# Self-attention's weighted sum as unsplit float32 matmuls on two column halves, with denominators summed on GpSimd

### Which function is being tuned?

```python
def _L0_attn_ref(x, wq, wk, wv, wo):
    N_HEADS, HEAD_DIM = 16, 64
    SCALE = HEAD_DIM ** (-0.5)
    xq = jnp.einsum('bsh,oh->bso', x, wq)
    xk = jnp.einsum('bsh,oh->bso', x, wk)
    xv = jnp.einsum('bsh,oh->bso', x, wv)
    xq = xq.reshape(bsz, N_HEADS, seqlen, HEAD_DIM)   # xk, xv alike
    scores = jnp.einsum('bhid,bhjd->bhij', xq, xk) * SCALE
    scores = jax.nn.softmax(scores, axis=-1)
    out = jnp.einsum('bhij,bhjd->bhid', scores, xv)
    out = out.reshape(bsz, seqlen, N_HEADS * HEAD_DIM)
    return jnp.einsum('bso,ho->bsh', out, wo)
x = x + _L0_attn_ref(_layernorm(x, axis=-1), wq, wk, wv, wo)
```

### What was edited?

Values and probabilities stay whole, in float32. The weighted sum of a group's four key blocks is issued in one go at the group's last step, in pairs of matmuls: even query chunks go to output partitions 0 to 63, odd ones to 64 to 127, 256 columns each. GpSimd adds the four blocks' probabilities in place of making low halves, and one pair of matmuls with ones sums them over the partitions. The maxima are turned and spread by four matmuls with a broadcast stationary operand, and written by one activation in place of four. The division works on 128 x 256 in place of 64 x 512, and its two parts now stand at the first step of the next group, around the maximum. The weights' columns are reordered on the host, even chunks first.

```diff
@@ -169,14 +171,14 @@
...
-    v_hi = sb("v_hi", [P, HG, KB, 2, DH], F32R)
-    v_lo = sb("v_lo", [P, HG, KB, VL], F32R)
-    probs = sb("probs", [P, 2, POS], F32)
-    p_hi, p_lo = sb("p_hi", [P, 4, POS], F32R), sb("p_lo", [P, 4, POS], F32R)
+    vals = sb("vals_self", [P, HG, KB, DH], F32)
+    probs = sb("probs", [P, PB, POS], F32)
+    p_sum = sb("p_sum", [P, 2, POS], F32)
+    ones = sb("ones", [P, DH], F32)
+    ident_r = sb("ident_r", [P, P], F32R)
     attn = sb("attn", [P, C // 2, PT], F32)
-    neg_max = sb("neg_max", [P, 4, KB], F32)
-    turned_and_inverse = sb("turned_and_inverse", [P, POS], F32)
-    turned, inv_sum = turned_and_inverse[0:DH, :], turned_and_inverse[DH:P, 0:POS // 32]
+    neg_max = sb("neg_max", [P, 4, KB], F32R)
+    turned, inv_sum = sb("turned", [P, HALF], F32), sb("inv_sum", [P, HALF // 32], F32)
     moments, rstd = sb("moments", [P, NT, 2], F32), sb("rstd", [P, 2, NT], F32)
...
@@ -265,31 +268,39 @@
...
-            def low_probs(m, ml):
-
-                pool.wait_ge(p_hi_ready, m + 1)
-                pool.tensor_tensor(p_lo[:, ml % 4], probs[:, ml % 2], p_hi[:, ml % 4].bitcast(F32),
-                                   ALU.subtract).then_inc(p_lo_ready, 1)
+            def sum_probs(m, g, ml):
+
+                b, total = ml % KB, p_sum[:, ml // KB % 2, :]
+                if b == 0:
+                    return
+                pool.wait_ge(p_ready, m + 1)
+                if b == 1:
+                    wait_for(pool, ov_full, g - 1)
+                    pool.tensor_tensor(total, probs[:, (ml - 1) % PB, :], probs[:, ml % PB, :], ALU.add).then_inc(sum_step, 1)
+                else:
+                    pool.wait_ge(sum_step, g * (KB - 2) + b - 1)
+                    pool.tensor_tensor(total, total, probs[:, ml % PB, :], ALU.add)\
+                        .then_inc(p_sum_ready if b == KB - 1 else sum_step, 1)
             def steps(part, slot, has_before, has_next):
                 for k in range(STEPS):
-                    if has_next or k + LAG_ST < STEPS:
-                        low_probs(part * STEPS + k + LAG_ST, k + LAG_ST)
+                    ahead = k + LAG_ST
+                    if has_next or ahead < STEPS:
+                        sum_probs(part * STEPS + ahead, part * HG + ahead // KB, ahead)
                     if k == 6 and has_next:
                         whole_tokens(part + 1)
             weights_low(pool, range(2, len(WEIGHT_PIECES)))
             whole_tokens(0)
...
@@ -308,40 +319,36 @@
...
-                    act.activation(v_hi[:, 2 * i:2 * i + 2, :, 0, :],
-                                   bank.rearrange("p (g b d) -> p g b d", g=2, b=KB),
-                                   ACT.Copy).then_inc(v_hi_ready, 1)
-
-            def exponentials(m, ml):
+                    wait_for(act, ov_full, part * HG + 2 * i + 2 if not isinstance(part, int) or part >= 0 else 0)
+                    act.activation(vals[:, 2 * i:2 * i + 2, :, :], bank.rearrange("p (g b d) -> p g b d", g=2, b=KB),
+                                   ACT.Copy).then_inc(v_ready, 1)
+
+            def exponentials(m, ml, g):
                 act.wait_ge(st_full, m + 1)
-                wait_for(act, p_lo_ready, m - 1)
-                act.activation(probs[:, ml % 2, :], st[:, ml % 2, :], ACT.Exp, scale=DH ** -0.5)
-                act.activation(p_hi[:, ml % 4, :], st[:, ml % 2, :], ACT.Exp, scale=DH ** -0.5).then_inc(p_hi_ready, 1)
+                wait_for(act, ov_full, g - 1)
+                act.activation(probs[:, ml % PB, :], st[:, ml % 2, :], ACT.Exp, scale=DH ** -0.5).then_inc(p_ready, 1)
             def steps(part, slot, has_before, has_next):
                 jobs = jobs_of(has_before, has_next)
                 for k in range(STEPS):
+                    if k % KB == 0 and (k > 0 or has_before) and (has_next or k // KB + 1 < HG):
+                        max_row(part * HG + k // KB + 1, k // KB + 1, slot)
                     if has_next or k + LAG_ST < STEPS:
-                        exponentials(part * STEPS + k + LAG_ST, k + LAG_ST)
+                        ahead = k + LAG_ST
+                        exponentials(part * STEPS + ahead, ahead, part * HG + ahead // KB)
                     if k % KB == 1 and (has_next or k + 2 * KB < STEPS):
                         ahead = k // KB + 2
                         high_keys(part * HG + ahead, ahead, part + ahead // HG, slot)
                     if k in jobs and jobs[k][0] != "wo":
                         act.wait_ge(job_full, jobs_before(part) + FIRST_JOBS.index(jobs[k]) + 1)
                         evacuate(jobs[k], 1 - slot, part)
-                    if k % KB == 2 and (has_next or k // KB + 2 < HG):
-                        ahead = k // KB + 2
-                        max_rows(part * HG + ahead, ahead, slot)
-
-            def max_rows(g, gl, slot):
+
+            def max_row(g, gl, slot):
                 act.wait_ge(max_turned, g + 1)
-                row = q_lo[slot if gl < HG else 1 - slot][0:KB, gl % HG].rearrange("p c t -> p (c t)")
-                for b in range(KB):
-                    last = act.activation(row[:, b * P:(b + 1) * P], ov[0:KB, (gl + 1) % 2, 0:P], ACT.Copy,
-                                          scale=ident[0:KB, b:b + 1])
-                last.then_inc(max_rows_ready, 1)
+                row = q_lo[slot if gl < HG else 1 - slot][0:1, gl % HG].rearrange("p c t -> p (c t)")
+                act.activation(row, ov[0:1, (gl + 1) % 2, :], ACT.Copy).then_inc(max_rows_ready, 1)
             def high_keys(g, gl, own_part, slot):
@@ -423,35 +423,37 @@
...
-
-                done = g * 2
                 dve.wait_ge(ov_full, g + 1)
                 wait_for(dve, attn_ready, g)
-                dve.transpose(turned, ov[DH:P, gl % 2, :]).then_inc(div_step, 1)
-                dve.wait_ge(div_step, done + 1)
-                dve.reciprocal(inv_sum, turned.rearrange("p (n r) -> p n r", r=32)[:, :, 0]).then_inc(div_step, 1)
+                dve.transpose(turned[:], ov[:, gl % 2, HALF:POS]).then_inc(div_step, 1)
+                dve.wait_ge(div_step, g * 2 + 1)
+                dve.reciprocal(inv_sum[:], turned[:].rearrange("p (n r) -> p n r", r=32)[:, :, 0]).then_inc(div_step, 1)
             def divide_last(g, gl):
+
                 dve.wait_ge(div_step, g * 2 + 2)
-                dve.transpose(turned, inv_sum.rearrange("p (n o) -> p n o", o=1).broadcast_to([DH, POS // 32, 32]))\
+                dve.transpose(turned[:], inv_sum[:].rearrange("p (n o) -> p n o", o=1).broadcast_to([P, HALF // 32, 32]))\
                    .then_inc(inv_ready, 1)
                 dve.wait_ge(inv_ready, g + 1)
-                for odd in range(2):
-                    view = lambda a: a.rearrange("p (c t) -> p c t", c=C)[:, odd::2, :]
-                    out = dve.tensor_tensor(attn[DH * odd:DH * odd + DH, :, gl * GT:(gl + 1) * GT],
-                                            view(ov[0:DH, gl % 2, :]), view(turned), ALU.mult)
-                out.then_inc(attn_ready, 1)
+                by_chunk = lambda a: a.rearrange("p (c t) -> p c t", c=C // 2)
+                dve.tensor_tensor(attn[:, :, gl * GT:(gl + 1) * GT], by_chunk(ov[:, gl % 2, 0:HALF]), by_chunk(turned[:]),
+                                  ALU.mult).then_inc(attn_ready, 1)
             def steps(part, slot, has_before, has_next):
                 jobs = jobs_of(has_before, has_next)
                 for k in range(STEPS):
                     if k == 0 and has_next:
                         tokens(part + 1)
+                    done = k // KB - 1
+                    if k % KB == 0 and (k > 0 or has_before):
+                        divide_first(part * HG + done, done % HG)
                     if has_next or k + LAG_SM < STEPS:
                         maximum(part * STEPS + k + LAG_SM, k + LAG_SM)
-                    if k % KB == KB - 1:
-                        divide_first(part * HG + k // KB, k // KB)
-                    if k in jobs:
+                    if k % KB == 0 and (k > 0 or has_before):
+                        if k == KB:
+                            wait_for(dve, wo_full, part)
+                        divide_last(part * HG + done, done % HG)
+                    if k in jobs and jobs[k][0] != "v":
                         rest(jobs[k], 1 - slot, part)
                     if not has_next and FIRST_MEANS <= k <= FIRST_MEANS + MEANS_EARLY:
@@ -464,21 +466,16 @@
...
-
-            dve.wait_ge(ones_ready, 5)
+
+            dve.wait_ge(ones_ready, 4)
             for job in FIRST_JOBS:
                 if job[0] != "v":
                     rest(job, 0, -1)
             for kind, i in START:
...
@@ -542,25 +539,28 @@
...
-
                 pe.wait_ge(max_ready, (g + 1) * KB)
-                pe.transpose(ov[0:KB, (gl + 1) % 2, 0:P], neg_max[:, gl % 4, :], ident[:]).then_inc(max_turned, 1)
-
-            def weighted(m, ml, g, has_next):
-
-                b, gl = ml % KB, ml // KB % HG
-                pe.wait_ge(p_hi_ready, m + 1)
```

(82 more changed lines are left out.)

### What did one profiled run look like?

One profiled execution on the slowest core, in us unless ns is written; L12 is line 12 of the kernel. 1 busy time (PEld: TensorE's weight loads), 2 busy tenths in 40 slices (PEclk: granted clock), 3 DMA queues, 4 the chain that ended last, 5 costly groups with the idle time before them and its releaser, 6 DMA issues. The chain is left out here.

```text
span 920.2 us, 15435 instructions
## 1 busy us (share of the span) xinstructions
PE 846.8 (92%) x4756; PEld 665.3 (72%) x4756; DVE 686.4 (75%) x1484; ACT 597.2 (65%) x1250; POOL 452.7 (49%) x368
## 2 busy tenths in 40 slices
PE   2899999999899999899999987689999489999998
PEld 2588687787587787687787765566656378888887
DVE  4879889799679799699799796756886665555554
ACT  3788888788678788688898785435445442323222
POOL 8156756656556656656666675527676140000000
PEclk9999999999899999999999999589999659999999
DMA  4000000000000000000000100900000000000000
GB/s 140 1 1 1 2 1 1 1 1 1 4 1 1 1 1 1 4 1 1 1 1 2 40 0 3 263 1 1 1 1 0 1 0 2 11 0 11 0 11 11
DMA packets 17725, 12.18 MB, mean 13 GB/s; under 512 B 9440, under 2 KB 16864, under 8 KB 17520
## 3 DMA queue, kind: packets, MB, share of 16 engines
q1 hardware_dynamic: 17648, 11.24, 4.3%
HBM read 10.19 MB, written 1.05 MB: 12 GB/s over the span
## 5 line engine op out<-in xcount | busy, mean ns | idle before, releaser
L279 POOL TENSOR_TENSOR p_lo<-probs,p_hi 128x512 fp32r<-128x512 f32 x256 | 330.3, 1291 | 207.9 <-ACT p_hi L320 205.3
L394 DVE TENSOR_REDUCE neg_max<-scores 128x1 f32<-128x512 f32 x256 | 174.1, 689 | 26.1 <-PE scores L540 19.7
L319 ACT ACTIVATE probs<-scoresT 128x512 f32<-128x512 f32 x256 | 151.3, 591 | 63.2 <-PE scoresT L578 61.3
L320 ACT ACTIVATE p_hi<-scoresT 128x512 fp32r<-128x512 f32 x256 | 151.0, 590 | 0.0
L558 PE MATMUL out_and_sum<-p_hi,v_hi 128*128 128x512 f32 x256 | 110.5, 432 | 16.0 <-ACT q_lo L342 9.8
L1205 ACT ACTIVATE gate<-g 128x512 f32<-128x512 f32 x72 | 42.9, 597 | 119.2 <-PE u L1326 119.2
L1280 DVE TENSOR_TENSOR hidden<-gate,u 128x512 f32<-128x512 f32 x72 | 49.3, 687 | 77.3 <-ACT gate L1205 77.1
L540 PE MATMUL scores<-qk 128*128 128x512 f32 x256 | 101.3, 397 | 3.2 <-DVE neg_max L394 1.6
L561 PE MATMUL out_and_sum<-p_lo,v_hi 128*128 128x512 f32 x256 | 101.7, 397 | 0.6 <-POOL p_lo L279 0.6
L559 PE MATMUL out_and_sum<-p_hi,v_lo 128*66 128x512 f32 x256 | 101.3, 396 | 0.0
L578 PE MATMUL scoresT<-q_lo,keys_ones 128*128 128x512 f32 x256 | 101.3, 396 | 0.0
(11 more groups left out here) (207 smaller groups left out, 1787.6 us busy)
## 6 DMA issues: line engine op xcount, KB each, us to landing
ctx_rep<-in_ctxT SPq DMA_DIRECT2D x4, 616.0 KB, 7.6
up<-in_up SPq DMA_DIRECT2D x2, 1024.0 KB, 6.9
x_res<-in_x SPq DMA_DIRECT2D x4, 256.0 KB, 3.7
down<-in_down SPq DMA_DIRECT2D x1, 1024.0 KB, 8.9
out<-x_res SPq DMA_DIRECT2D x4, 256.0 KB, 2.3
attn<-in_wqT SPq DMA_DIRECT2D x1, 512.0 KB, 5.2
attn<-in_wkT SPq DMA_DIRECT2D x1, 512.0 KB, 6.1
wvT<-in_wvT SPq DMA_DIRECT2D x1, 512.0 KB, 6.9
```

What stands on the lines that cost most here:

```text
L279: pool.tensor_tensor(p_lo[:, ml % 4], probs[:, ml % 2], p_hi[:, ml % 4].bitcast(F32), ALU.subtract).then_inc(p_lo_ready, 1)
L319: act.activation(probs[:, ml % 2, :], st[:, ml % 2, :], ACT.Exp, scale=DH ** -0.5)
L320: act.activation(p_hi[:, ml % 4, :], st[:, ml % 2, :], ACT.Exp, scale=DH ** -0.5).then_inc(p_hi_ready, 1)
L394: dve.tensor_reduce(neg_max[:, ml // KB % 4, ml % KB:ml % KB + 1], sc[:, ml % 2, :], AX.X, ALU.max, negate=True).then_inc(max_ready, 1)
```

### How long did it take before?

| what | value |
|---|---|
| median of 3 runs (lowest, highest) | 921.65 us (917.26, 925.66) |
| the profiled execution's span | 920.2 us |
| PE busy | 846.8 us, 92% |
| PEld busy | 665.3 us, 72% |
| DVE busy | 686.4 us, 75% |
| ACT busy | 597.2 us, 65% |
| POOL busy | 452.7 us, 49% |
| granted TensorE clock, mean | 0.959 |

### What did the forecast say?

The prediction took gapless TensorE as the bound before, and a closed loop through TensorE, ACT and VectorE in groups with projections after. It summed 921.65 - 6 (TensorE's work) + 29 (loop) to about 945 us, range 907 to 966.

### What happened to the run time?

Run time went up by 2.4%.

The changed kernel takes 944.03 us (median; 941.81 to 945.68) against 920.22 us for the kernel before in the same comparison: ratio 1.0245, 95% interval 1.0209 to 1.028. It is slower by 2.4%.

A forecast was written before the change was run, and what follows sets the result against it.

The forecast's parts named there:

- The two column halves run side by side: In TensorE's weighted sums: float32 matmuls on two halves overlap, about 0.45 us per round, five rounds about 2.45 us.
- TensorE's own work hardly changes: On TensorE: its work stays nearly equal, minus 0.1 us for each of 64 groups, about minus 6 us.
- The forecast's own two terms: TensorE's time per group: 2.74 us for three weighted matmuls of four steps before, 2.75 us for burst and spread after.
- The new order closes a loop of 9.5 us: Groups with projections: burst, projection, eviction, VectorE's queue, next projection; 9.5 against 8.45 us, 28 x 1.05 = plus 29 us.
- burst and spread: Loop term on TensorE: the gathered float32 matmuls and the four that spread the maxima, 2.75 us.
- VectorE's queue: Loop term on VectorE: low halves, first division part, maximum, second part, next low halves, 3.95 us.
- the next projection and scores: Loop term on TensorE after VectorE's last low halves: projection 0.7 us, then scores 0.7 us.
- Groups without projections of queries and keys stay within 0.2 us: Groups outside the 28 with projections: time per group within 0.2 us of before.
- The lighter work of ScalarE, GpSimd and VectorE does not end the time before: On the three engines beside TensorE: fewer exponentials, low values, transposes and products, none of which ends the time before.
- The 6 us: TensorE's own saving, minus 0.1 us for each of 64 groups, about minus 6 us in the sum.
- The forecast's rival: Banks and step lags absorb the burst, TensorE stays gapless: 0.2 to 0.35 us saved per group, about 905 us; over 1% faster: 0.22.

### Why was the prediction right, and where a step of it was off?

**The main cause.** The changed kernel is slower because the burst of weighted matmuls stands ahead of the projection in TensorE's program. VectorE then idles during the burst's end, the projection and the eviction (2.09 us in the trace), and ahead of the next burst TensorE stands still for 1.05 us until VectorE has made the low halves that free its bank. This happens in 28 groups: burst to burst took 9.53 us against 8.48 us before, 29.4 us in all, and 7.1 us were won elsewhere. With the projection put ahead of the burst and nothing else changed, the period fell to 8.38 us and the kernel took 899.99 us instead of 944.03; with only VectorE's low halves moved ahead of the second part of the division, it was 9.08 us and 928.05 us. With no burst at all, one key block per step, TensorE waited for no other engine in the stretch looked at, but four visits to the float32 pairs per group instead of one made the period 9.42 us and the time 962.23 us.

**Step by step.**

1. *The two column halves run side by side.* Right. The forecast read it from the value projections, where eight matmuls on 32-column tiles took 1.07 us. Four pairs took 1.78 us, 0.445 us each, for 256 columns in each half, while the full-width float32 matmuls of the output projection take 0.223 us for 128 columns (two records 0.112 us apart): a pair costs what one matmul of its width would. The burst with denominators took 342.70 - 340.39 = 2.31 us. The forecast had 2.45, though five rounds at its own 0.45 us are 2.25. The Trainium skill, "FP8 and Floating Point Precision", section "TensorE Precision Notes", says that true float32 makes four passes through the array; 256 columns four times in 0.445 us, beside a 512-column float32r matmul each 0.23 us, agree with it.
2. *TensorE's own work hardly changes, minus 0.1 us per group.* Right: with the projection ahead of the burst, where TensorE waits for no one, a group took 8.38 us against 8.48 us. The forecast's own two terms, 2.74 us before and 2.75 us after, don't give the 0.1 us. It is the matmul that turned the maxima before, which no term names: from 126.06 to 126.40 us of the kernel before, it and the weighted matmul behind it took 0.34 us, 0.11 us more than a weighted matmul alone. Fewer, wider float32r matmuls and fewer, slower float32 ones cost the same here, so the arithmetic as such could win or lose little.
3. *The new order closes a loop of 9.5 us.* Right in its path, in its place (low halves two steps on, for the bank pair) and in its number of groups. That the size came out within 0.03 us (9.53) is in part luck, as its terms missed both ways: burst and spread 2.59 us for 2.75, the projection until ScalarE starts on it 0.97 for 0.7, the eviction 0.63 for 0.7, VectorE's queue 3.74 for 3.95, the next projection and scores 1.60 for 1.4. The forecast came from adding the durations of one queue in its program order, from the one event that VectorE has to wait for, the eviction behind the burst, to the one that TensorE waits for. The Trainium skill, "Perfetto Trace Analysis", section "Tensor Engine Instruction (MATMUL, LD_WEIGHTS)", says that VectorE and ScalarE are strict FIFO; the trace agrees, since the first part of the division, whose sums were there by about 342.8 (342.17 and a modelled 0.60 us), was begun only at 345.38, behind the low halves, with VectorE idle until 344.58.
4. *Groups without projections of queries and keys stay within 0.2 us.* Right in sum, not one by one: 8.21, 6.75, 6.12, 10.79 (after) against 7.94, 7.22, 6.15, 10.63 us (before).
5. *The lighter work of ScalarE, GpSimd and VectorE does not end the time before.* The forecast gave these savings nothing, and this step missed in the last part. There no projections load TensorE, and it waited for ScalarE's rows of maxima, which stand in ScalarE's queue among the exponentials: 4.7 us from 524 to 560 us, with ScalarE busy for 86% of the 42 us from 524 to 566. After the change ScalarE was busy for 57%, that wait was gone, and 43.8 us became 39.6. Half the exponentials are gone and the maxima are written by one activation instead of four; no run separates the two. The 6 us that the forecast credited evenly to 64 groups, the 28 whose period the loop sets included, were really this 4.2 us and 2.9 us at the start; the sum came out right with the wrong address.

The rows that show the last step, both from within the last part. The kernel before, TensorE's wait, then the window's busy times (PE, PEld, DVE, ACT and POOL, clock, DMA share, GB/s):

```profile
PE out_and_sum L558 <- ACT q_lo L342: 4.7, 5, 1.3
...
524.00:566.00 42.00, 36.72 (x154) 24.99 (x152) 32.83 (x81) 36.06 (x77) 33.30 (x26) 1.00 0.00 1
```

In the changed kernel, whose last part runs from 548 to 587 us:

```profile
549.00:587.00 38.00, 35.32 (x221) 20.73 (x221) 23.84 (x71) 21.54 (x37) 24.29 (x19) 1.00 0.00 1
```

**Why large savings brought nothing.** ScalarE, VectorE and GpSimd lost 151, 88 and 86 us of busy time. Outside the last part they hardly held TensorE before (from 60 to 524 us it waited 4.1 us for ScalarE's rows of maxima and once, 2.9 us, for VectorE's low values), so that time was not on the path, and it could not pay for a stop that the order puts onto it.

**The other side.** The forecast's rival, that the two banks absorb the burst and TensorE stays gapless, was put at about 905 us. It was not what happened, but it is what the kernel becomes with the projection ahead of the burst (899.99 us).

### What carries over to other kernels?

When work is gathered into one burst, look at what now stands behind it on the same engine and which other engine lives on it. Put the piece that feeds the other engine ahead of the burst, so that its eviction and everything after it runs under the burst. Cost such a change by following one round of the loop through the queues in program order, not by busy sums: here three engines lost 325 us of busy time together and the kernel became slower. Gather float32 matmuls on column tiles together all the same, since with one pair per step each visit to them between full-width float32r matmuls cost 0.33 us; full-width float32 matmuls cost nothing of the kind.

### What did the runs show of the hardware that was not expected?

- In the kernel that does one key block per step, a change between full-width float32r matmuls and 64-column float32 pairs cost about 0.33 us there and back, almost the pair itself (0.445 us). Full-width float32 matmuls between float32r ones cost no such thing: the output projection filled the 3.80 us from 112.70 to 116.50 with its own 3.57 us and one float32r matmul of 0.23 us. One block per step instead of four in one go took 1.04 us more per group (9.42 against 8.38 us), and 962.23 us in all.
- Float32 matmuls on 32-column tiles followed at once by pairs on 64-column tiles cost nothing between them. With the projection put ahead of the burst, a value projection starts at 145.96 and the burst at 146.96, 1.00 us, which is the projection's own pace, and the burst's four pairs take their usual 1.78 us. In the changed kernel a value projection starts at 157.88 behind the float32r matmuls that spread the maxima, and the first float32r matmul behind it, at 158.88, is followed by the next only 0.33 us later instead of 0.23. The kernel with the projection ahead of the burst, then the changed kernel (the first timeline's window ended inside the burst, hence x10):

```profile
145.96 1.07 PE L521 MATMUL projected<-wvT,x_part 128*32 128x256 f32 x16
146.96 1.30 PE L557 MATMUL out_and_sum<-probs,vals_self 128*64 128x256 f32 x10
...
148.74 0.60 PE L561 MATMUL out_and_sum<-p_sum,ones 128*64 128x256 f32 x4
```

```profile
157.88 1.07 PE L521 MATMUL projected<-wvT,x_part 128*32 128x256 f32 x16
158.88 0.50 PE L574 MATMUL scoresT<-qk 128*128 128x512 f32 x1
159.21 0.39 PE L578 MATMUL scoresT<-q_lo,keys_ones 128*128 128x512 f32 x1
```

- After a stop at a part's border TensorE can come back at the lower clock. In the changed kernel it idled 2.63 us ahead of 396.48, with nothing in the profile that it waited for, and its 512-column matmuls then started 0.43 us apart instead of 0.23; the granted clock from 396 to 401 us was 0.50, the 1.2 GHz level of the two. The kernel before had such a stop too (3.22 us ahead of 244.60, then 0.43 us apart, within the border of 16.78 us), and at another border, of 13.62 us, it waited 2.91 us for VectorE's low values; all seven borders together differ by 1.0 us, so they don't explain the difference. The timeline of the changed kernel:

```profile
396.48 0.79 PE L574 MATMUL scoresT<-qk 128*128 128x512 f32 x1 [2.63 <-issue]
397.06 0.63 PE L578 MATMUL scoresT<-q_lo,keys_ones 128*128 128x512 f32 x1
397.49 0.63 PE L537 MATMUL scores<-qk 128*128 128x512 f32 x1
397.92 0.63 PE L574 MATMUL scoresT<-qk 128*128 128x512 f32 x1
```

The window from 396 to 401 us of the same run (PE, PEld, DVE, ACT and POOL busy, then the granted clock):

```profile
396.00:401.00 5.00, 4.53 (x12) 3.56 (x13) 2.36 (x5) 3.08 (x6) 1.28 (x1) 0.50 0.02 5
```
